# Conditioned FFN: three eighths of the condition's product on VectorE, out rows rounded on ScalarE, y's first pair loaded earlier

### What does this kernel compute?

```python
xr = x.reshape(Bx, Tx, 8, LATENT)                       # LATENT = 128, FFN = 512
h = jnp.einsum('btel,elf->btef', xr, W1) + b1
h = jax.nn.gelu(h, approximate=False)
y = jnp.einsum('btef,efl->btel', h, W2) + b2
y = y.reshape(Bx, Tx, Dx)
eo = jax.nn.silu(emb) @ emb_W + emb_b                   # emb: (4, 1024), emb_W: (1024, 2048)
scale, shift = jnp.split(eo[:, None, :], 2, axis=-1)
hn = _layernorm(y, ln_g, ln_b) * (1.0 + scale) + shift
proj = jax.nn.silu(hn) @ out_W + out_b
return x + proj
```

### What does the change do?

- The condition's product is cut at 640 rows in place of 768: TensorE multiplies five blocks of 128 rows, VectorE forms the dots over 384 rows. The 64 dots are placed anew and end with item 19 (chunk 2). The rows for VectorE are loaded in three pieces, at items 1, 5 and 10; the condition and its tanh are handled in two halves.
- The rounding of the out matrix's row blocks (16 casts of 128 x 512) goes from VectorE to ScalarE, at chunk 0 of the same item. The subtraction stays on VectorE.
- At item 20 the wait for all dots stands between y's first and second load instead of ahead of both.

```diff
--- before.py
+++ after.py
@@ -56,15 +56,17 @@
 
 
     EMB_ITEM = 9
-    EMB_LOAD = {n: n - 3 for n in range(3, 9)}
-    REST_LOAD = {1: 0, 2: 1}
+    EMB_LOAD = {3: 1, 4: 2, 6: 3, 7: 4, 8: 0}
+    REST_LOAD = {1: (0, slice(0, 6)), 5: (1, slice(6, 11)), 10: (2, slice(11, NE))}
     OUT_BEHIND = HG
-    assert KE == 6 and KR == 2 * P
+    assert KE == 5 and KR == 3 * P and NE == 16
     DOT_ITEM = 4
-    DOTS = {(4, 0): 1, (4, 1): 2, (4, 2): 2, (4, 3): 1, (9, 2): 12, (20, 0): 2, (20, 1): 1}
-    DOTS.update({(n, c): 1 for n in (5, 6, 7, 8, 10, 11, 12, 13, 14, 16, 19) for c in (2, 3)})
-    DOTS.update({(n, c): 2 for n in (15, 17, 18) for c in range(C)})
-    DOTS.update({(n, C - 1): 1 for n in (15, 17, 18)})
+
+    DOTS = {(4, 1): 1, (4, 2): 2, (9, 2): 8, (16, 2): 2, (19, 1): 1, (19, 2): 2}
+    DOTS.update({(n, 1): 1 for n in (5, 6, 8, 10, 12, 14)})
+    DOTS.update({(n, 2): 3 for n in (5, 6, 8, 10, 12, 14)})
+    DOTS.update({(n, 2): 2 for n in (7, 11, 13)})
+    DOTS.update({(n, c): c + 1 for n in (15, 17, 18) for c in range(3)})
     assert sum(DOTS.values()) == NE * B and min(DOTS) >= (DOT_ITEM, 0)
 
     TURN_ITEM = EMB_ITEM + 2
@@ -103,7 +105,7 @@
         oW_hi = at("oW_hi", [P, G, D], 0, F32R)
         oW_lo = at("oW_lo", [P, G, D], 32 * KB, F32R)
         S0 = 64 * KB
-        cols = at("cols", [P, ROWS], S0 + 1024)
+        cols = at("cols", [P, ROWS], S0 + 4224)
         emb_rows = at("emb_rows", [P, BANK], S0 + 1536)
         cond_silu = at("cond_silu", [P, KE, 32], S0 + 3584)
         emb = at("emb", [P, B, NE], S0 + 4608)
@@ -123,13 +125,14 @@
         R0 = S0 + 10752
 
 
-        emb_raw = [at(f"emb_raw{k}", [P, 2 * D], R0 + o * KB) for k, o in enumerate((0, 120))]
-        emb_raw += [at(f"emb_raw{2 + k}", [P, 2 * D], (16 + 8 * k + 16 * (k // 2)) * KB) for k in range(4)]
+        emb_raw = [at("emb_raw0", [P, 2 * D], R0)]
+        emb_raw += [at(f"emb_raw{1 + k}", [P, 2 * D], (16 + 8 * k + 16 * (k // 2)) * KB) for k in range(4)]
         emb_cols = at("emb_cols", [P, NE, KR], R0 + 104 * KB)
-        cond_all = at("cond_all", [P, B, KR], R0 + 128 * KB)
-
-        cond_all_tanh = at("cond_all_tanh", [P, B, KR], S0 + 5632)
-        dot_out = [at(f"dot_out{k}", [P, KR], o) for k, o in enumerate((S0, S0 + 9728))]
+
+
+        cond_all = [at(f"cond_all{k}", [P, 2, KR], o) for k, o in enumerate((R0 + 128 * KB, S0 + 5632))]
+        cond_all_tanh = at("cond_all_tanh", [P, 2, 2, KR], R0)
+        dot_out = [at(f"dot_out{k}", [P, KR], o) for k, o in enumerate((S0, S0 + 8704))]
         wraw = at("wraw", [P, 2, 2 * FF], R0 + 8 * KB)
         W = at("W", [P, WS, 4, FF], R0 + 16 * KB, F32R)
         xT_raw = at("xT_raw", [P, 2, TA], R0 + 48 * KB)
@@ -173,12 +176,13 @@
         w0_rounded = sem("w0_rounded")
         w0_split = sem("w0_split")
         w_rounded = sem("w_rounded")
+        o_rounded = sem("o_rounded")
         w_split = sem("w_split")
         cond_tanh = sem("cond_tanh")
         silu_cond_done = sem("silu_cond_done")
         cond_zeroed = sem("cond_zeroed")
         emb_landed = [sem(f"emb_landed{k}") for k in range(KE)]
-        rest_landed = sem("rest_landed")
+        rest_landed = [sem(f"rest_landed{k}") for k in range(len(REST_LOAD))]
         cond_all_landed = sem("cond_all_landed")
         cond_all_ready = sem("cond_all_ready")
         cond_all_silu = sem("cond_all_silu")
@@ -253,6 +257,10 @@
 
         def stored_proj(k):
             return last_proj(k) if k < 2 else psum[:, 6, (k - 2) * P:(k - 1) * P]
+
+
+        def raw_count(j):
+            return 32 * sum(q % 2 == j % 2 for q in range(1, j + 1))
 
         def half_of(h):
             return slice(h * HG, (h + 1) * HG)
@@ -314,12 +322,16 @@
                     sp.wait_ge(w_split, 2 * (SPLIT_AT[n - 1] + 1))
                     load_raw(SPLIT_AT[n - 1] + 2)
                 if n in REST_LOAD:
-                    half = slice(REST_LOAD[n] * NE // 2, (REST_LOAD[n] + 1) * NE // 2)
-                    sp.dma_start(emb_cols[:, half], emb_rest[:, half]).then_inc(rest_landed, 16)
+                    k, cut = REST_LOAD[n]
+                    sp.dma_start(emb_cols[:, cut], emb_rest[:, cut]).then_inc(rest_landed[k], 16)
                 if n == 2:
-                    sp.dma_start(cond_all[:].rearrange("p b k -> p (b k)"), cond_rest.to_broadcast([P, B * KR])
-                                 ).then_inc(cond_all_landed, 16)
+                    for k in range(2):
+                        sp.dma_start(cond_all[k][:].rearrange("p b k -> p (b k)"),
+                                     cond_rest[:, 2 * k * KR:2 * (k + 1) * KR].to_broadcast([P, 2 * KR])
+                                     ).then_inc(cond_all_landed, 16)
                 if n in EMB_LOAD:
+                    if EMB_LOAD[n] == 0:
+                        sp.wait_ge(cond_all_silu, 2)
                     load_emb(EMB_LOAD[n])
                 if n == TURN_ITEM - 1:
                     sp.wait_ge(emb_copied, 1)
@@ -330,11 +342,12 @@
                     sp.dma_start(out_b_all[:], out_b.rearrange("(o d) -> o d", o=1).to_broadcast([P, D])
                                  ).then_inc(out_b_landed, 16)
                     sp.wait_ge(emb_chunk, 1)
-                    sp.wait_ge(emb_dot, NE * B)
                     for s in range(2):
                         sp.wait_ge(y_stored[s], 16 * len(range(s, Y0_ITEM + 1, 2)))
-                    for p in range(2):
-                        load_y(p)
+                    load_y(0)
+
+                    sp.wait_ge(emb_dot, NE * B)
+                    load_y(1)
                 if n == N - 1:
                     sp.wait_ge(slo_done, 2)
                     load_y(3)
@@ -419,6 +432,15 @@
             def round_x(n):
                 act.wait_ge(x_landed[n % 2], 16 * ((n + n % 2) // 2))
                 nc.scalar.copy(xT_hi[:, n % 2], xT_raw[:, n % 2]).then_inc(xhi_done, 1)
+
+            def round_out_rows(j):
+                g = LOADS[j][1]
+                act.wait_ge(wraw_landed[j % 2], raw_count(j))
+                if g >= OUT_BEHIND:
+                    act.wait_ge(emb_chunk, 1)
+                for h in range(2):
+                    half = slice(h * FF, (h + 1) * FF)
+                    nc.scalar.copy(oW_hi[:, g, half], wraw[:, j % 2, half]).then_inc(o_rounded, 1)
 
             def gelu(m):
                 n, c = divmod(m, C)
@@ -502,9 +524,13 @@
                 if (n, c) == (1, 0):
                     act.wait_ge(cond_zeroed, 1)
                     nc.scalar.activation(cond_silu[:, :, 0:B], cond_cols, ACT.Tanh, scale=0.5).then_inc(cond_tanh, 1)
-                if (n, c) == (3, 2):
-                    act.wait_ge(cond_all_landed, 16)
-                    nc.scalar.activation(cond_all_tanh[:], cond_all[:], ACT.Tanh, scale=0.5).then_inc(cond_all_ready, 1)
+                if (n, c) in ((3, 0), (3, 2)):
+                    k = c // 2
+                    act.wait_ge(cond_all_landed, 2 * 16)
+                    nc.scalar.activation(cond_all_tanh[:, k], cond_all[k][:], ACT.Tanh, scale=0.5
+                                         ).then_inc(cond_all_ready, 1)
+                if c == 0 and n in SPLIT_AT and LOADS[SPLIT_AT[n]][0] == "O":
+                    round_out_rows(SPLIT_AT[n])
                 if (n, c) == (26, 0):
                     root(0)
                     nc.scalar.preload_act_table(ACT.Gelu)
@@ -558,21 +584,20 @@
             def split_raw(j, h):
                 kind, g = LOADS[j]
                 half = slice(h * FF, (h + 1) * FF)
+                raw = wraw[:, j % 2, half]
                 if kind == "W":
                     hi, lo = W[:, g % WS, 2 * h], W[:, g % WS, 2 * h + 1]
                     if g >= WS:
                         dve.wait_ge(s2_done, C * (LAST_ITEM[g - WS] + 1))
+                    if j == 0:
+                        dve.wait_ge(w2_landed, 16)
+                    else:
+                        dve.wait_ge(wraw_landed[j % 2], raw_count(j))
+                    nc.vector.tensor_copy(hi, raw).then_inc(w_rounded, 1)
+                    dve.wait_ge(w_rounded, 2 * g + h + 1)
                 else:
                     hi, lo = oW_hi[:, g, half], oW_lo[:, g, half]
-                    if g >= OUT_BEHIND:
-                        dve.wait_ge(emb_chunk, 1)
-                if j == 0:
-                    dve.wait_ge(w2_landed, 16)
-                else:
-                    dve.wait_ge(wraw_landed[j % 2], 32 * sum(q % 2 == j % 2 for q in range(1, j + 1)))
-                raw = wraw[:, j % 2, half]
-                nc.vector.tensor_copy(hi, raw).then_inc(w_rounded, 1)
-                dve.wait_ge(w_rounded, 2 * j + h + 1)
+                    dve.wait_ge(o_rounded, 2 * g + h + 1)
                 nc.vector.tensor_tensor(lo, raw, hi.bitcast(F32), ALU.subtract).then_inc(w_split, 1)
 
 
@@ -622,20 +647,22 @@
                 dve.wait_ge(silu_cond_done, 1)
                 nc.vector.tensor_scalar(part, part, 0.5, None, ALU.mult).then_inc(silu_cond_done, 1)
 
-            def silu_cond_all():
```

(21 more changed lines are left out.)

### What did one profiled run look like?

How to read it: one execution, slowest core, us unless ns; L and a number is a source line. 1 busy time by engine, 2 the same in 40 slices (tenths; PEclk the granted TensorE clock), 3 DMA queues, 4 the chain that set the end, 5 groups by cost and what they waited for, 6 DMA issues and landing times.

```text
span 712.5 us, 8302 instructions
## 1 busy us (share of the span) xinstructions
PE 708.2 (99%) x3148; PEld 580.7 (81%) x3148; DVE 546.9 (77%) x686; ACT 450.9 (63%) x495; POOL 96.9 (14%) x68
## 2 busy tenths in 40 slices
PE   9999999999999999999999999999999999999998
PEld 6888886888888878888888888888888888888887
DVE  6888998999888879889976868767678676687511
ACT  6787785778778778898872665554455454555500
POOL 0000000000000010200112332331322322322100
PEclk9999999999999999999999999999999999999999
DMA  5577572663422723223169766667565676565531
GB/s 179 177 267 256 194 257 90 180 142 125 149 92 86 251 74 119 100 78 119 47 232 279 222 195 187 181 193 226 176 212 155 191 221 197 188 177 135 162 118 60
DMA packets 55896, 119.15 MB, mean 167 GB/s; under 512 B 11936, under 2 KB 33056, under 8 KB 52784
## 3 DMA queue, kind: packets, MB, share of 16 engines
q1 hardware_dynamic: 42752, 101.67, 41.0%
q0 software_dynamic: 4608, 16.78, 12.0%
q10 hardware_dynamic: 8496, 0.16, 0.7%
HBM read 68.24 MB, written 33.59 MB: 143 GB/s over the span
## 4 chain that ended last, share of the span: by engine, by line
PE 98%; DMA 1%; ACT 0%; issue 0%; SPq 0%; DVE 0%; DVEq 0%; ACTq 0%
PE psum L896 47%; PE psum L874 24%; PE psum L858 24%; PE psum L952 2%; DMA xT_raw<-in_xT 1%; PE psum L885 1%; PE psum L904 1%; PE psum L918 0%; ACT y_stage L450 0%; ACT g_raw L437 0%; SPq L347 0%; DVE res L832 0%; DVEq L90 0%; ACT xT_hi L421 0%; ACTq L442 0%
## 5 line engine op out<-in xcount | busy, mean ns | idle before, releaser
L614 DVE TENSOR_TENSOR g_lo<-g_raw,g_hi 128x1024 fp32r<-128x1024 f32 x128 | 157.6, 1232 | 37.8 <-ACT g_hi L443 35.5
L437 ACT ACTIVATE g_raw<-psum,cols 128x1024 f32<-128x1024 f32 x127 | 141.7, 1116 | 56.2 <-PE psum L858 43.3
L896 PE MATMUL psum<-oW_hi,s_lo 128*128 128x512 f32 x496 | 152.7, 389 | 0.0
L896 PE MATMUL psum<-oW_lo,s_hi 128*128 128x512 f32 x496 | 152.7, 389 | 0.0
L896 PE MATMUL psum<-oW_hi,s_hi 128*128 128x512 f32 x496 | 152.6, 389 | 0.0
L858 PE MATMUL psum<-xT_hi,W 128*128 128x512 f32 x508 | 136.3, 390 | 0.8 <-ACT g_raw L437 0.8
L874 PE MATMUL psum<-g_hi,W 128*128 128x512 f32 x512 | 136.9, 389 | 0.0
L805 DVE TENSOR_TENSOR res<-psum,res 128x1024 f32<-128x1024 f32 x31 | 37.9, 1224 | 99.0 <-PE psum L896 92.8
L858 PEld LDWEIGHTS psum<-xT_hi,W 128*128 128x128 f32 x508 | 95.1, 188 | 22.0 <-ACT g_raw L437 1.2
L874 PEld LDWEIGHTS psum<-g_hi,W 128*128 128x128 f32 x512 | 96.1, 188 | 20.0
L896 PEld LDWEIGHTS psum<-oW_hi,s_lo 128*128 128x128 f32 x496 | 93.1, 188 | 19.4
(11 more groups left out here) (79 smaller groups left out, 619.6 us busy)
## 6 DMA issues: line engine op xcount, KB each, us to landing
y_scratch<-y_stage SPq DMA_DIRECT2D x32, 512.0 KB, 3.0
yb<-y_scratch SPq DMA_DIRECT2D x16, 1024.0 KB, 4.8
res<-in_x SPq DMA_DIRECT2D x32, 512.0 KB, 6.2
res<-out_b_all POOLq DMA_DIRECT2D x32, 512.0 KB, 4.5
xT_raw<-in_xT SPq DMA_DIRECT2D x31, 512.0 KB, 4.4
out<-res SPq DMA_DIRECT2D x31, 512.0 KB, 4.1
emb_raw<-in_emb_W SPq DMA_DIRECT2D x6, 1024.0 KB, 7.3
wraw<-in_out_W SPq DMA_DIRECT2D x16, 256.0 KB, 4.9
```

The source lines that it names most:

```text
L437: nc.scalar.activation(g_raw[:, m % 2], ring(m), ACT.Gelu, bias=cols[:, R_B1 + k:R_B1 + k + 1]).then_inc(gelu_done, 1)
L614: nc.vector.tensor_tensor(g_lo[:, m % 2], g_raw[:, m % 2], g_hi[:, m % 2].bitcast(F32), ALU.subtract).then_inc(glo_done, 1)
L896: mm = nc.tensor.matmul(proj(q)[:, half], v[:, g, cut], w[:, g, half], start=(g == 0 and k == 0), stop=(g == G - 1 and k == 2))
```

### How long did it take before?

| | |
|---|---|
| time, median of three runs | 714.12 us |
| the profiled execution's own time | 714.42 us |
| its span | 712.5 us |
| TensorE matmul (PE) busy | 708.2 us (99%) |
| VectorE (DVE) busy | 546.9 us (77%) |
| ScalarE (ACT) busy | 450.9 us (63%) |
| GpSimd (POOL) busy | 96.9 us (14%) |
| out rows' rounding on VectorE (L574) | 16 casts of 128 x 512, 0.420 us each |
| VectorE's subtractions | 0.69 us at 128 x 512, 1.23 us at 128 x 1024 |
| VectorE's dots over 256 rows (L638) | 64 of 0.419 us |
| ScalarE's cast of 128 x 512 (L484) | 0.620 us |
| x loads of 512 KB (L272), issue to landing | median 4.3 us |
| granted TensorE clock, mean of the core | 1.0 |
| moved by DMA | 119.15 MB, 167 GB/s |

### What was predicted before the run?

The prediction took TensorE, busy for 99% of the span, as the bound. From 714.1 us it took 0.9 us for the condition's product and 1.4 us for the stall near 254 us, giving 711.8 us, range 711.0 to 713.8 us.

### Did it help?

Run time stayed within half a per cent, down by 0.22%.

The changed kernel takes 712.36 us, the median of ten runs (711.6 to 713.6), against 714.09 us before in ten runs (712.89 to 714.98). The ratio is 0.9978 with a 95% interval of 0.9969 to 0.9987, so the kernel became faster by 0.22% (1.7 us between the medians). The profiled execution took 712.52 us and its span is 710.7 us.

The account below looks back on a forecast made before the run.

Parts of the forecast that it names:

- the earlier load of y: Near 254 us: y's loads leave near 237 us, x lands near 248.5 us, most of TensorE's 1.5 us stall goes, 1.4 us gained.
- The shorter product: Condition's product at item 9: 40 matmuls in place of 48 take 0.88 us off TensorE's 5.29 us, on the path.
- The engine totals: Off the path: 64 dots add 8.6 us to VectorE, 6.7 us of rounding leaves it; ScalarE takes up about 9.9 us.
- VectorE's fullness: Six items with an out block and four dots: VectorE's waits for ScalarE no longer fit, TensorE waits; slower given 0.08.
- The rule by which the slower end was priced: Six items: about 10.8 us of VectorE work in 10.9 us costs TensorE about 0.7 us each, ending at 716 us.

### Why was the prediction right, and the step that it left out?

**The main cause of the gain is the earlier load of y.** Putting the last three dots and the wait back to item 20, with all else of the change left in, gave 714.05 us, the time of before; moving three dots out of item 20 in the kernel before, and nothing else, gave 712.25 us, 0.11 us from the time of the changed kernel. The mechanism is the one forecast: before, both loads of y (1 MB each) left SyncE at 239.99 us, the x load issued at 244.21 us took 7.9 us to land, ScalarE idled 2.9 us, and TensorE resumed late. After, the loads left at 236.09 us, which was forecast as near 237, the x load landed after 5.2 us, forecast as 4.3 (the median of these loads in the trace before is 4.4), and ScalarE idled 0.2 us. The forecast read TensorE as 0.92 us late where it resumes; the chain has it 0.75 us late (a group of 1.37 us at 241.25 us and eight of 1.36 us end at 253.50 us, and the next begins at 254.25 us). With the 0.57 us of the two long groups behind it, the sum is 1.3 us and not 1.5. The forecast counted 1.4 us as gain and the trace shows 1.63 us, 1.68 us with this part alone, because the stall also left smaller long groups behind (1.47 us at 270 us the largest), which it did not count. So this term came close in part by two errors that offset each other.

By these runs the x load waits for the y loads ahead of it. In three kernels with both y loads issued some 4 us ahead of the x load it took 7.9 to 8.0 us, in four with both some 8 us ahead 4.3 to 5.4 us, and with one 8 us and the other 4 us ahead 4.2 us. The Trainium skill says on the page "DMA: Bandwidth & Descriptors", section "Queues, rings and completion order", that each DMA engine consumes the descriptors of an issuing engine's ring in ring order. These traces agree with it (7.9 us behind two late megabytes, 4.2 us with only one of them late). They would look much the same if the transfers shared the DMA engines' rate; no run separates the two.

**The shorter product was right to the row.** 5.29 us for six row blocks gives 0.88 us for one. Forty matmuls took 4.43 us, 0.86 us less. Leaving out the sixth block alone in the kernel before, with VectorE's work unchanged, gave 713.43 us, a ratio of 0.9984 (0.9975 to 0.9994).

**The engine totals were right.** The dots grew by 134 ns each (553 for 419), forecast as 130, and ScalarE took up 9.1 us of rounding, forecast as 9.9.

**The step that failed is the sum's missing term: VectorE's fullness was given a chance, but no microseconds.** The forecast treated the added dots as lying off the path, against 6.7 us of rounding that leaves VectorE, and named lost time in six items only as the way to a slower kernel. Ahead of the condition's matmuls TensorE loses 1.04 us more in the changed kernel's trace than before. Not all of it is the change's. Two further kernels, in which only the last dots and the y loads were put back, have the same code up to item 16, and they lose 0.49 and 0.42 us there.

What repeats are two long groups of TensorE, near 78 and 89 us, behind the dots of items 5 and 6: 0.12 and 0.12 us, 0.11 and 0.15 us, 0.24 and 0.15 us too long in these three traces, so 0.2 to 0.4 us in all. They are gone when the dots of items 4 to 8 are narrowed to 256 columns, and 0.28 us each when the out rows' rounding goes back to VectorE. That much the runs show as the price of a full VectorE.

The largest part, 0.67 us near 67 us, behind the dots of item 4, did not repeat. It is there where the x load that ScalarE rounds near 59 us is late. In the changed kernel's trace ScalarE waited 1.26 us for that load. Where it waited 0.17 to 0.64 us, in two kernels with the wide dots and two with the old ones, nothing was lost near 67 us. With 0.89, 0.97 and 1.11 us of waiting TensorE lost 0.30, 0.11 and 0.24 us there; the 0.11 us is a kernel with the old dots. So this loss went with the late x load; that VectorE's fuller list made it larger is argued from these few values and no run tried it. What delays that load, and whether the change makes it more likely, stays open.

The forecast took 2.3 us off the time, and the medians give 1.7 us. The 0.2 to 0.4 us that repeats is part of the missing 0.6 us; the rest the runs do not settle: the kernel with the second y load alone put back took 711.78 us, with an interval that overlaps that of the changed kernel. The 1.79 us between the two traces also hold 0.34 us of a shorter start-up; the start-up took 6.35 to 7.14 us over eight traces, so that part is scatter. The rest of the change without the earlier load of y gave no gain that can be measured: 714.05 us, a ratio to the kernel before of 0.9997 (0.9988 to 1.0005).

**The rule by which the slower end was priced fell as well.** It said that an item with about 10.8 us of work for VectorE in 10.9 us loses some 0.7 us. With the out rows' rounding put back on VectorE, each such item has about 0.84 us more work than in the changed kernel, and the kernel took 712.35 us, no more than the changed kernel. TensorE lost 0.86 us in three groups behind the dots of items 4, 5 and 6, and nothing that the chain shows behind those of items 8, 10, 12 and 14, though each of these has an out block and four dots too. In that kernel items 5, 6, 8 and 12 each keep VectorE busy for 11.18 us without a gap, 0.30 us more than TensorE's item of 10.88 us, and only items 5 and 6, which are neighbours, cost about that. Items 8 and 12 follow a lighter item, in which VectorE still had to wait for ScalarE (0.25 us in each case). So by these rows the price of a full item depends on what stands ahead of it; no run moved the dots to try this. Moving the rounding to ScalarE was worth nothing measurable.

**What of the change did not act.** The order of the first y load and the wait for all dots makes no difference in the changed kernel: all dots are done before SyncE gets there, and both loads leave together, at 236.09 us. It acts only where the dots are late. With three dots in item 20 and the wait between the two loads the kernel took 711.78 us, with the wait ahead of both 714.05 us.

### What carries over to other kernels?

When an engine stalls on a load, look at what was issued just ahead of it on the same queue and ask what held that back: here three small dots off the critical path set the moment of a 2 MB transfer, and with it some 1.6 us of lost time on the bounding engine. Before cutting the bounding engine's work by handing it to a busy helper, add a term for the helper, and do not set two of its fullest items side by side: 0.86 us was gained, 0.2 to 0.4 us of it went back every time, and with the early load undone nothing of the rest could be measured (ratio 0.9997). To settle differences of 0.2%, cut the chain of waits into the same pieces in every kernel and compare the pieces, since the start-up alone ran from 6.35 to 7.14 us. Take more than one trace of the same code before a piece is believed: the stretch ahead of the product took 106.00, 105.45 and 105.38 us with the same code.

### What did the runs show of the hardware that was not expected?

The start-up, up to the first group of twelve matmuls, took from 6.35 to 7.14 us in the eight traces, although the changes do not touch it; 0.8 us is half of the gain under study. The late piece of the first half took 238.26 to 238.45 us in the five kernels without the stall and 239.94 to 240.16 us in the three with it, so this piece is far steadier than the times. The piece ahead of the condition's matmuls is not: three traces with the same code there gave 106.00, 105.45 and 105.38 us, and the difference goes with one x load that took 5.6 us to land in the first of them and 4.8 and 4.9 us in the others. More work on a nearly full VectorE showed little on TensorE. With the rounding back on VectorE it had 3.4 us more (8 casts of 0.42 us) ahead of the condition's matmuls, and that stretch took 105.82 us, between these three; the other 3.4 us behind them left 238.26 against 238.31 us.
